# The closing norm of the last layer as a piece of its own, and the order of the pieces in a step of four engines

### Which function is being tuned?

```python
def _layer(x, ...):                       # run twice, DEPTH = 2
    h = shift_token(x)
    q, k, v = split(h @ wqkv)             # 8 heads of 64
    q, k = rotary_xpos(l2norm(q) * qs, l2norm(k) * ksc)
    x = x + local_attention(q, k, v) @ wo # windows of 128, one window back
    h = layer_norm(shift_token(x)) * lg + lb
    a, g = split(h @ w1 + b1)
    return x + (a * gelu(g)) @ w2 + b2

x = layernorm(x + attn_ref(x, ...))       # first block, written out as x_norm
x = layernorm(x + ffn_ref(x, ...))        # second block; this norm is the closing norm
```

### Which lines change?

The closing norm becomes pieces of a fourth unit of a step, `out`: `closing` on VectorE and `last_norm` on GpSimd. It is the unit whose `finish` ran in the step before; a last step holds it alone. On VectorE `closing` is the first piece of the list. On GpSimd `last_norm` stands behind `rows_in` and `carry_x`, and `tables_in` moves behind it. Beside this some pieces change places on all four engines, in both layers: on TensorE `qk_turn` 0 and `probs_turn` 2; on VectorE `by_cos` 0, `probs_out` 1 and `gated` 1 move up; on ScalarE `v_ahead` moves down to between the two parts of `gelu`, and `oT_out` goes before `v_shift`.

```diff
     def layers(eng, step, ready=None):
-        step(None, None, (0, 0, 0))
-        step(None, (0, 0, 0), (0, 0, 1))
+        def done(l, w, b):
+
+            return (l, w, b) if l == DEPTH - 1 else None
+
+        step(None, None, None, (0, 0, 0))
+        step(None, None, (0, 0, 0), (0, 0, 1))
         for l in range(DEPTH):
-            step((l, 0, 0), (l, 0, 1), (l, 1, 0))
-            step((l, 0, 1), (l, 1, 0), (l, 1, 1))
+            step(done(l - 1, NW - 1, 1), (l, 0, 0), (l, 0, 1), (l, 1, 0))
+            step(done(l, 0, 0), (l, 0, 1), (l, 1, 0), (l, 1, 1))
             with eng.Fori(1, NW - 1) as w:
-                step((l, w, 0), (l, w, 1), (l, w + 1, 0))
-                step((l, w, 1), (l, w + 1, 0), (l, w + 1, 1))
+                step(done(l, w - 1, 1), (l, w, 0), (l, w, 1), (l, w + 1, 0))
+                step(done(l, w, 0), (l, w, 1), (l, w + 1, 0), (l, w + 1, 1))
             more = l < DEPTH - 1
             if more and ready:
                 ready()
-            step((l, NW - 1, 0), (l, NW - 1, 1), (l + 1, 0, 0) if more else None)
-            step((l, NW - 1, 1), (l + 1, 0, 0) if more else None, (l + 1, 0, 1) if more else None)
+            step(done(l, NW - 2, 1), (l, NW - 1, 0), (l, NW - 1, 1), (l + 1, 0, 0) if more else None)
+            step(done(l, NW - 1, 0), (l, NW - 1, 1), (l + 1, 0, 0) if more else None, (l + 1, 0, 1) if more else None)
+        step((DEPTH - 1, NW - 1, 1), None, None, None)
     @block.tensor
@@ -1313,7 +1318,7 @@
             if part == 1:
                 mm.then_inc(h0_full.sem, 1)
-        def step(mlp, att, frt):
+        def step(out, mlp, att, frt):
             do(att, scores, 0)
             do(mlp, out_project)
             do(att, scores, 1)
@@ -1330,8 +1335,8 @@
             do(frt, project, 2)
             do(mlp, hidden, 1, 0)
             do(mlp, hidden, 1, 1)
+            do(frt, qk_turn, 0)
             do(att, probs_turn, 2)
-            do(frt, qk_turn, 0)
             do(mlp, down, 0)
             do(att, probs_turn, 3)
             do(frt, qk_turn, 1)
@@ -1481,20 +1486,24 @@
                 dve.tensor_tensor(X[:, bass.ds((b * NW + w) * D, D)], H0[:, 0:D], x1[:], ALU.add)\
                     .then_inc(x_ready.sem, 1)
             else:
-                m = n - UNITS
                 dve.tensor_tensor(yres[:], H0[:, 0:D], x1[:], ALU.add)\
                     .then_inc(x_ready.sem, 1)
-                dve.wait_ge(*x_ready(n))
-                dve.wait_ge(xn_loaded[b], 16 * (w + 1))
-                dve.wait_ge(*y_ready(m - 1))
-                dve.tensor_tensor(ysum[:], yres[:], xn[b][:], ALU.add).then_inc(ysum_ready.sem, 1)
-                dve.wait_ge(*ysum_ready(m))
-                dve.bn_stats(st2[:], ysum[:]).then_inc(st2_ready.sem, 1)
-                dve.wait_ge(*st2_ready(m))
-                dve.sem_inc(passed_dve, 1)
-                dve.bn_aggr(mv2[:], st2[:]).then_inc(mv2_ready.sem, 1)
-
-        def step(mlp, att, frt):
+
+        def closing(l, w, b):
+            n = n_of(l, w, b)
+            m = n - (DEPTH - 1) * UNITS
+            dve.wait_ge(*x_ready(n))
+            dve.wait_ge(xn_loaded[b], 16 * (w + 1))
+            dve.wait_ge(*y_ready(m - 1))
+            dve.tensor_tensor(ysum[:], yres[:], xn[b][:], ALU.add).then_inc(ysum_ready.sem, 1)
+            dve.wait_ge(*ysum_ready(m))
+            dve.bn_stats(st2[:], ysum[:]).then_inc(st2_ready.sem, 1)
+            dve.wait_ge(*st2_ready(m))
+            dve.sem_inc(passed_dve, 1)
+            dve.bn_aggr(mv2[:], st2[:]).then_inc(mv2_ready.sem, 1)
+
+        def step(out, mlp, att, frt):
+            do(out, closing)
             do(att, row_max, 0)
             do(att, row_max, 1)
             do(mlp, residual)
@@ -1507,18 +1516,18 @@
             do(att, row_max, 2)
             do(frt, norm_sum, 0)
             do(mlp, zT_out)
+            do(frt, by_cos, 0)
             do(att, row_max, 3)
-            do(frt, by_cos, 0)
             do(frt, by_sin, 0)
+            do(att, probs_out, 1)
             do(frt, norm_sum, 1)
             do(frt, by_cos, 1)
-            do(att, probs_out, 1)
             do(att, shares, 2)
             do(mlp, gated, 0)
             do(frt, by_sin, 1)
             do(att, shares, 3)
+            do(mlp, gated, 1)
             do(att, probs_out, 2)
-            do(mlp, gated, 1)
             do(att, probs_out, 3)
             do(mlp, finish)
@@ -1612,23 +1621,23 @@
                 g = act.activation(gel[0:TAIL, FULL, :], H1[gate, W:2 * W], ACT.Gelu, bias=bias1[gate, l, 1, FULL:])
             g.then_inc(gel_ready.sem, 1)
-        def step(mlp, att, frt):
+        def step(out, mlp, att, frt):
             do(att, exponents, 0)
             do(mlp, yT_out)
             do(frt, xT_out)
             do(att, exponents, 1)
             do(frt, squares, 0)
-            do(frt, v_ahead)
             do(att, exponents, 2)
             do(frt, squares, 1)
             do(att, exponents, 3)
             do(mlp, gelu, 0)
+            do(frt, v_ahead)
             do(mlp, gelu, 1)
             do(frt, qT_out)
             do(frt, v_out)
             do(frt, kT_out)
+            do(att, oT_out)
             do(frt, v_shift)
-            do(att, oT_out)
         layers(act, step)
@@ -1721,7 +1730,7 @@
                 pool.tensor_copy(yT[b][:, 0:1], yT[b][:, W:W + 1]).then_inc(yT_carried.sem, 1)
         def last_norm(l, w, b):
-            m = n_of(l, w, b) - UNITS
+            m = n_of(l, w, b) - (DEPTH - 1) * UNITS
             pool.wait_ge(*mv2_ready(m))
             pool.sem_inc(passed_pool, 1)
             pool.tensor_scalar(ve2[:], mv2[:, 1:2], LN_EPS, None, ALU.add).then_inc(var2_eps.sem, 1)
@@ -1739,10 +1748,11 @@
         pool.wait_ge(carries_zero, 3 * B)
         pool.wait_ge(t["loaded0"], 16 * N_FRONT)
-        def step(mlp, att, frt):
-            do(frt, tables_in)
+        def step(out, mlp, att, frt):
             do(frt, rows_in)
             do(frt, carry_x)
+            do(out, last_norm)
+            do(frt, tables_in)
             do(mlp, rstd_of)
             do(frt, roots, 0)
             do(frt, rot_sum, 0)
@@ -1753,8 +1763,6 @@
             do(mlp, carry_y)
             do(att, carry_v)
             do(att, carry_k)
-            if mlp and mlp[0] == DEPTH - 1:
-                last_norm(*mlp)
         layers(pool, step)
```

### Where does the old version spend its time?

How to read it: one execution, slowest core, us unless ns; L and a number is a source line. 1 busy time by engine, 2 the same in 40 slices (tenths; PEclk the granted TensorE clock), 3 DMA queues, 4 the chain that set the end, 5 groups by cost and what they waited for, 6 DMA issues and landing times.

```text
span 2316.7 us, 59779 instructions
## 1 busy us (share of the span) xinstructions
PE 2098.8 (91%) x18784; PEld 1694.5 (73%) x18784; DVE 1690.1 (73%) x5146; ACT 1260.6 (54%) x3342; POOL 1220.0 (53%) x1810
## 2 busy tenths in 40 slices
PE   4899899899887599999999999999999999999997
PEld 4688888888876377777777777777777676777775
DVE  3698898898995367676767676767677777777674
ACT  3565565565542255555555555555555555555552
POOL 1555645645645445454545454546565555656552
PEclk9899999999999799999999999999999999999998
DMA  3000000000003200000000000000000000000000
GB/s 101 1 6 6 10 5 6 10 5 6 10 6 127 82 2 1 0 0 0 0 0 0 0 0 0 0 2 11 12 11 9 14 9 14 9 14 9 9 14 10
DMA packets 33478, 30.64 MB, mean 13 GB/s; under 512 B 10382, under 2 KB 32228, under 8 KB 33380
## 3 DMA queue, kind: packets, MB, share of 16 engines
q1 hardware_dynamic: 33380, 29.32, 4.0%
HBM read 20.92 MB, written 8.39 MB: 13 GB/s over the span
## 4 chain that ended last, share of the span: by engine, by line
PE 49%; issue 5%; POOL 5%; ACT 3%; DVE 3%; POOLq 1%; DVEq 0%; ACTq 0%
PE f_H L1300 13%; PE f_H L1312 8%; PE f_F L1181 6%; PE f_F L1182 6%; PE f_O L1243 3%; PE f_O L1257 3%; PE f_T L1229 3%; PE f_F L1191 2%; PE f_S L1216 2%; ACT L1586 2%; PE f_H L1303 1%; PE f_H L1287 1%; POOL f_rstd L1711 1%; ACT f_E L1586 1%; POOL f_kT L1696 1%
## 5 line engine op out<-in xcount | busy, mean ns | idle before, releaser
L1398 DVE CUSTOM_DVE_ANT_0 f_masked<-r_mask,f_S 128x192 f32<-128x192 f32 x512 | 155.1, 351 | 155.9 <-PE f_S L1216 155.9
L1586 ACT ACTIVATE f_E<-f_masked,f_nmax 128x192 f32<-128x192 f32 x512 | 228.2, 448 | 8.3 <-DVE f_nmax L1398 5.9
L1663 POOL TENSOR_TENSOR f_rn<-f_rf,r_nhalf 128x8 f32<-128x8 f32 x128 | 213.8, 1670 | 10.6
L1412 DVE TENSOR_SCALAR f_E<-f_E,f_rsum 128x192 f32<-128x192 f32 x512 | 208.6, 449 | 9.1
L1702 POOL COPY f_V<-f_V 128x512 f32<-128x512 f32 x64 | 39.2, 612 | 302.6 <-PE f_O L1257 302.6
L1669 POOL TENSOR_TENSOR f_rot<-f_rc,f_rs 128x512 f32<-128x512 f32 x128 | 162.8, 1272 | 49.2 <-DVE f_rs L1384 49.2
L1300 PEld LDWEIGHTS f_H<-f_zT,f_w 128*128 128x128 f32 x1280 | 157.9, 196 | 34.1 <-DVE f_zT L1458 17.1
L1419 DVE COPY f_ET<-f_T 128x384 f32<-128x384 f32 x256 | 141.3, 552 | 55.8 <-PE f_T L1229 54.3
L1300 PEld LDWEIGHTS f_H<-f_zT,r_w 128*128 128x128 f32 x1280 | 154.9, 192 | 30.8 <-issue 15.3
L552 DVE SCALAR_TENSOR_TENSOR a_conv<-a_pre,a_cw,a_conv 128x256 f32<-128x256 f32 x288 | 150.5, 580 | 18.7 <-ACT a_prem L700 18.7
L1300 PE MATMUL f_H<-f_zT,f_w 128*128 128x128 f32 x1280 | 160.0, 282 | 3.3 <-DVE r_uT L1468 1.7
(11 more groups left out here) (236 smaller groups left out, 6046.6 us busy)
## 6 DMA issues: line engine op xcount, KB each, us to landing
x_norm<-r_X SPq DMA_DIRECT2D x32, 128.0 KB, 1.7
f_xn<-x_norm SPq DMA_DIRECT2D x32, 128.0 KB, 2.1
out_dram<-f_y SPq DMA_DIRECT2D x32, 128.0 KB, 1.7
r_X<-in_x_dram SPq DMA_DIRECT2D x2, 1792.0 KB, 11.5
r_rope<-in_rope_dram SPq DMA_DIRECT2D x1, 2048.0 KB
r_wqkv<-in_wqkv_dram SPq DMA_DIRECT2D x1, 1536.0 KB
f_wqkv<-in_wqkv_dram SPq DMA_DIRECT2D x1, 1536.0 KB
r_w<-in_w_dram SPq DMA_DIRECT2D x1, 1364.0 KB
```

The costliest lines, as they stand in the source:

```text
L1398: low = dve.tensor_tensor_reduce(masked[g % 2][:, j, :], mask[:, window, j, :], S[j][:, (g % 2) * BAND:(g % 2 + 1) * BAND], 1.0, 3e38, ALU ...
L1412: share = dve.tensor_scalar(E[g % 2][:, j, :], E[g % 2][:, j, :], rsum[:, h:h + 1], None, ALU.mult)
L1586: e = act.activation(E[g % 2][:, j, :], masked[g % 2][:, j, :], ACT.Exp, scale=-1.0, bias=nmax[:, h:h + 1], accum_out=psum_e[:, h:h + 1])
L1663: pool.tensor_tensor(rn[:, part, :], rf[:, part, :], nhalf[:, 0:FH], ALU.pow).then_inc(rn_ready.sem, 1)
```

### What were the times without the change?

| | before |
|---|---|
| time, median of 3 | 2318.23 us |
| the profiled execution: its time / its span | 2318.55 / 2316.7 us |
| TensorE busy | 2098.8 us (91%) |
| VectorE busy | 1690.1 us (73%) |
| ScalarE busy | 1260.6 us (54%) |
| GpSimd busy | 1220.0 us (53%) |
| TensorE busy, 1000 to 1400 us (first layer) | 385.63 of 400 us, clock 1.00 |
| TensorE busy, 1800 to 2200 us (last layer) | 377.99 of 400 us, clock 1.00 |
| GpSimd busy, 1000 to 1400 / 1800 to 2200 us | 204.28 / 235.69 us |

### Did it help?

The edit hardly moved the run time (-0.37%).

| | before | after |
|---|---|---|
| time, median of 7 | 2319.11 us | 2310.25 us (2308.79 to 2312.51) |
| ratio, 95% interval | | 0.9963 (0.9952 to 0.9973) |
| the profiled execution: its time / its span | 2318.55 / 2316.7 us | 2308.79 / 2307.0 us |

The change makes the kernel 8.9 us faster; 2306 us was predicted, with a range of 2294 to 2318, from a time before of 2318 us (the median of the three runs known then; this table has seven).

What follows compares the result with a forecast made beforehand. The prediction took TensorE, working in order through one step per unit, to bound the changed part. From 2318 us, less 14 for the last layer's spacing, plus 2 for the swaps, it forecast 2306 us, range 2294 to 2318.

Steps and rivals of the forecast that it cites:

- the norm's 2.4 us: Last layer, GpSimd: with the row copy put first, the closing norm's 2.4 us fall into time in which GpSimd was idle.
- The last layer falls back to the first one's spacing, 31 x 0.45 = 14 us: Last layer: without TensorE's wait for f_xw, unit spacing returns from 23.65 to 23.21 us, a gain of 14 us.
- The swaps cost 0 to 12 us, of which 2 were taken: Both layers: most swaps give nothing; one may lose 0 to 0.2 us a step over 62 steps; 2 us taken.
- The copy that was feared to come late: Third copy of the shares, behind part 1 of the gate: ends near 1907.1, TensorE needs the bank at 1907.19.
- the way to a slower kernel: VectorE's new order stalls TensorE 0.3 us in 62 steps, 19 us against 14 won: 2323 us; slower, chance 0.10.
- The extra last step adds nothing: End of the layer: the extra last step holds only work that already stood at the end, so nothing is added.

### Why was the prediction right, and which term was too large?

The main cause is the one that was forecast. In the last layer GpSimd made the closing norm and the rotary tables before it copied the rows of the coming unit, and TensorE waited about 1 us a step for that copy. The change puts the copy first: the wait, 15.6 us in 400, is gone, and the kernel takes 2310.25 us against 2319.11 (ratio 0.9963, 0.9952 to 0.9973). With all of the change in place but the norm and the tables ahead of the copy again, the kernel took 2320.83 us and TensorE waited 17.2 us in 400. With only the copy and its carry moved ahead of the tables in the kernel before, it took 2309.52 us. In that kernel the norm still stood ahead of the copy. So the order of GpSimd's list is the whole of it; that the norm became a piece of its own added nothing that can be measured, though the forecast had the norm's 2.4 us as what was in the copy's way. The piece of its own does allow one better order: copy, tables, norm, which is told below.

**The last layer falls back to the first one's spacing, 31 x 0.45 = 14 us.** This term, 14 us, put the last layer's longer steps down to the wait for the row copy. The mechanism was right and the size too large. A pair of steps, the time from a unit's end to that of the second unit behind it, took 47.52 us before, 46.58 in the first layer, and 47.02 after: half of the excess. Over the 28 steps in the middle of the layer that is 6.6 us. The first step, 23.38 us before and 22.44 after, adds 0.9, which makes 7.5. The last two steps differ by 2.0 us more between the two profiled runs (45.1 and 43.1); the granted clock was not the same there, and how much of it belongs to the change was not found out. The medians differ by 8.9 us. The forecast took GpSimd's time behind the copy as free, because GpSimd had been idle there. It did not ask what VectorE does in that time. The product of the tables (0.73 us) now runs when VectorE scales the first shares, and the two share operations take 0.96 us in one step of a pair and 0.67 in the other, against 0.55. TensorE transposes those shares next, and it waits 9.7 us in 400 for them, where it is 5.0 in the first layer. The trace before had a sign of it: the two took 0.69 us in one step of a pair, beside the tables and the row copy, and no wait showed it, as TensorE waited for the copy longer. With the tables cut to one column in the last layer, and the norm left whole, the shares took 0.55 us in every step, the wait was 5.0 us again, a pair took 46.47 us and the kernel 2303.58, 15.7 us under before. So the collision took back about 7 us. That kernel leaves out work that the result needs, so it doesn't show that a whole kernel can have all 14; of the whole kernels, the one with the tables between the row copy and the norm came nearest, with 2307.23 us and a pair of 46.74, some 12 us under before.

In the trace the first of the two share operations, listed alone, takes 0.73 us where the tables started 0.12 us before it and 0.45 where they started 0.40 before it; it ends 0.12 us behind the tables both times. The strongest case stands elsewhere in the step, in both layers, before and after: a share operation that starts 0.02 to 0.03 us behind a GpSimd TENSOR_TENSOR of 1.28 us on 128x512 takes 1.36 us instead of 0.32, and ends about 0.1 us behind it; TensorE has other work there and doesn't wait. The Trainium skill, SBUF — State Buffer, section "Who interferes with whom", says that VectorE and GpSimd share one pair of ports, and that where a VectorE instruction is in a 2-port mode, which tensor_scalar can enter, the one of the two engines' instructions that comes second is held until the first has finished. By that rule, the trace agrees for the tables and for the longer operation; that the shares run in such a mode, no row shows. For the norm's last operation it agrees in part only: with the tables moved ahead of the norm, that operation (1.24 us) began 0.63 us before the shares, and yet the first of them kept its 0.32 us and the pair of them lost 0.17. That kernel took 2307.23 us, 3 us less than the whole change, where I had expected 2 to 5 us more.

**The swaps cost 0 to 12 us, of which 2 were taken.** They cost nothing: alone in the kernel before they gave 2319.32 us, ratio 1.0003 (0.9994 to 1.0012), and the whole change without them gave 2311.9 us and a pair of 47.00 us, against 47.02. The copy that was feared to come late, the third one of the turned shares, ended at 1902.68 us, and TensorE turned the next shares at 1902.90, 0.22 us later. From there to the following scores are 3.87 us, before as after. The forecast had the copy end 1.1 us behind the last shares (its own terms add up to 1.2); it was 0.98, as the two gate operations start 0.26 us apart and not 0.34. For the same reason the way to a slower kernel, a stall of 0.3 us in 62 steps, did not come about.

**The extra last step adds nothing.** The forecast had it hold only what stood at the end before. The trace bears that out: from the last unit's end at 2300.53 us to the end of the span are 6.5 us, before 6.4 (2310.31 to 2316.7).

### What carries over to other kernels?

When a wait is taken away by changing the order on a helper engine, look not only at where the moved work finds idle time on that engine, but at what VectorE does just then: a GpSimd operation beside a critical VectorE one cost about 7 us here, nearly as much as the change won. The same pieces in the order copy, tables, norm lost less of it, 2307.23 us against 2310.25. In a list that an engine works through in order, put first what the busiest engine waits for. One pair of pieces exchanged did as much as a new unit, a new step and four new lists. Before costing a big rearrangement, find the one edge in it that the profile says is waited for.

### What did the runs show of the hardware?

The profiled runs differ at the end of the kernel, and TensorE's granted clock differs there with them. The last two units have no projections beside them, and TensorE has gaps. In the profiled run of the whole change the clock stayed at 1.00 through the first of these two steps; with the swaps undone, whose pairs take the same time, it fell to 0.80 and 0.86 on the mean, between its two levels of 1.2 and 2.4 GHz. In the 10 us ahead of these stretches TensorE was busy for 10.00 us in the one and 9.90 in the other, at a clock of 1.00 both times. The columns are the stretch, its length, the busy times of PE, PEld, DVE, ACT and POOL, the clock, the DMA share and GB/s; first the whole change, then the one without the swaps.

```profile
2257.00:2267.00 10.00, 7.93 (x132) 5.93 (x130) 6.67 (x28) 4.64 (x12) 4.11 (x8) 1.00 0.08 27
2267.00:2277.00 10.00, 8.33 (x61) 7.33 (x60) 5.37 (x22) 5.13 (x15) 0.00 (x0) 1.00 0.01 2
```

```profile
2260.00:2270.00 10.00, 7.17 (x51) 5.40 (x52) 7.68 (x35) 5.90 (x19) 3.52 (x8) 0.80 0.09 29
2270.00:2280.00 10.00, 8.94 (x54) 7.96 (x53) 3.37 (x11) 2.63 (x7) 0.00 (x0) 0.86 0.00 0
```

The two last units together took 43.1 us in the one and 46.3 in the other (2257.41 to 2300.53, 2257.13 to 2303.38); in the profiled runs of the other six kernels they took 44.9 to 45.9. The two kernels also differ in the order of some pieces, so whether the clock fell for that or by the run is not shown. A single run's span can't weigh an effect of 2 or 3 us here. The length of a pair of steps in the middle of the layer can: at the same place it differs by 0.01 to 0.04 us between the runs that have the same order on GpSimd, and within the run of the kernel before it goes from 47.42 to 47.53.

That a GpSimd TENSOR_SCALAR of 1.24 us held up two VectorE operations by 0.09 and 0.17 us in the two steps of a pair, and a TENSOR_TENSOR of 0.73 us on as many elements by 0.12 and 0.41, was not expected either. They also start at different times ahead of the shares. What makes the difference stays open.
